# Fourth attention of an eight-stage network: the low part of each weight piece is made by VectorE instead of GpSimd

**Profiler page.** The page is one execution under the profiler, slowest core; times in us unless marked ns, Lnnn a source line. Parts: engine busy times, 40 slices in busy tenths (PEclk is TensorE's granted clock), DMA queues, the critical chain, the costliest instruction groups (busy, mean ns, idle before and its releaser), DMA issues. The chain is left out here.

```text
span 1687.3 us, 23950 instructions
## 1 busy us (share of the span) xinstructions
PE 1451.0 (86%) x8012; PEld 989.1 (59%) x8012; DVE 1046.0 (62%) x2533; ACT 709.3 (42%) x1390; POOL 531.0 (31%) x755
## 2 busy tenths in 40 slices
PE   6899996799999889867777679878889999986997
PEld 3656564455555474443333457446678767874796
DVE  4676764522222494558888433769999999984323
ACT  3454541211111131068898321157667776761110
POOL 2121210100000101011111132558878998852111
PEclk9999998799999999975555689989999999997999
DMA  5000001233333002039999855311200120004792
GB/s 213 1 0 0 0 0 40 69 88 87 87 87 87 22 1 60 19 65 183 183 183 182 230 170 167 102 57 51 70 26 26 33 70 13 1 2 155 263 323 73
DMA packets 185836, 147.13 MB, mean 87 GB/s; under 512 B 143532, under 2 KB 161804, under 8 KB 183436
## 3 DMA queue, kind: packets, MB, share of 16 engines
q1 hardware_dynamic: 177852, 108.54, 25.9%
q0 software_dynamic: 5728, 33.95, 5.8%
q10 hardware_dynamic: 2160, 3.41, 0.7%
HBM read 97.50 MB, written 12.71 MB: 65 GB/s over the span
## 5 line engine op out<-in xcount | busy, mean ns | idle before, releaser
L2576 POOL TENSOR_SCALAR qs<-qs,neg_mean,rstdh 128x128 f32<-128x128 f32 x384 | 219.8, 588 | 3.4
L909 PE MATMUL psum<-xT,wgu 128*128 128x512 f32 x384 | 174.6, 598 | 2.2 <-PEq L855 2.2
L3170 DVE TENSOR_REDUCE m<-psum 128x1 f32<-128x1024 f32 x128 | 152.1, 1220 | 34.8 <-PE psum L3094 32.9
L3140 ACT ACTIVATE pi<-psum,nb,sq 128x1024 uint16<-128x1024 f32 x128 | 153.2, 1201 | 22.2 <-POOL nb L3158 21.1
L942 DVE TENSOR_TENSOR hT<-psum,silu 128x512 f32<-128x512 f32 x48 | 33.2, 692 | 183.0 <-ACT silu L932 183.0
L251 POOL TENSOR_TENSOR rstd<-ve,mhalf 128x4 f32<-128x4 f32 x14 | 14.4, 1027 | 390.5 <-DVE ve L233 390.5
L932 ACT ACTIVATE silu<-psum 128x512 f32<-128x512 f32 x48 | 28.7, 597 | 217.2 <-PE psum L909 217.2
L909 PEld LDWEIGHTS psum<-xT,wgu 128*128 128x128 f32 x384 | 73.7, 192 | 75.7 <-issue 73.3
L3094 PE MATMUL psum<-kT,qT 64*128 64x512 bf16 x256 | 77.6, 605 | 26.0 <-ACT pi L3140 22.3
L1981 POOL TENSOR_TENSOR rstdh<-veh,mhalf 128x4 f32<-128x4 f32 x40 | 40.3, 1008 | 184.1 <-DVE veh L1890 184.1
L920 PE MATMUL psum<-wd,hT 128*128 128x256 f32 x384 | 90.8, 379 | 0.4 <-DVE hT L947 0.4
(11 more groups left out here) (401 smaller groups left out, 3184.8 us busy)
## 6 DMA issues: line engine op xcount, KB each, us to landing
experts<-in_L_w SPq DMA_DIRECT2D x16, 608.0 KB, 7.3
wgu<-in_L_gu SPq DMA_DIRECT2D x30, 256.0 KB, 2.7
by_row<-L_comb SPq DMA_DIRECT2D x16, 384.0 KB, 4.3
by_row<-L_comb SPq DMA_DIRECT2D x16, 256.0 KB, 4.6
raw<-in_L_wproj SPq DMA_DIRECT2D x8, 512.0 KB, 3.6
L_outs<-xg SPq DMA_DIRECT2D x31, 128.0 KB, 3.2
v<-L_values ACTq DMA_DIRECT2D x13, 256.0 KB, 2.7
wd<-in_L_dn SPq DMA_DIRECT2D x24, 128.0 KB, 2.5
```

The lines of the kernel that those rows point to most:

```text
L909: last = nc.tensor.matmul(c.psum[:, 2 * half + side, :], wgu[:, u, k, side * P:(side + 1) * P], c.xT[:, k, half * HALF:(half + 1) * HALF], ...
L2576: last = g.tensor_scalar(part, part, neg_mean[:, n % 2, col:col + 1], rstd[:, n % 2, col:col + 1], ALU.add, ALU.mult)
L3140: nc.scalar.activation(pi[:, h % RING2, :], c.psum[:, 2 * ((i * H + h) % 3):2 * ((i * H + h) % 3) + 2, :].rearrange("p b n -> p (b n)"), A ...
L3170: g.tensor_reduce(m[:, h:h + 1], c.psum[:, 2 * ((i * H + h) % 3):2 * ((i * H + h) % 3) + 2, :], XY, ALU.max).then_inc(max_ready, 1)
```

**Starting point.**

| what | before |
|---|---|
| time, median of three runs | 1691.22 us (1690.99 to 1693.28) |
| the profiled execution, its time and its span | 1689.06 us, 1687.3 us |
| PE, DVE, ACT, POOL busy over the span | 86%, 62%, 42%, 31% |
| PE, DVE, ACT, POOL busy from 1120 to 1520 us (400 us: the rounds) | 353.6, 368.7, 269.8, 335.2 us |
| granted clock of TensorE in that stretch, by 40 us | 0.83 0.92 0.86 1.00 1.00 1.00 1.00 1.00 1.00 0.91 |
| start of the 32 rounds on GpSimd (the first operation of `normalise`) | 1122.8 to 1495.0 us |
| distance of those starts, prepared rounds that also quantise (5, 7, 9) | 15.9 us |
| the same, prepared rounds that do not (4, 6, 10, 13, 14, 17 to 22) | 12.3 us |
| the same, rounds 15 and 16, not prepared | 9.9 us |
| the same, rounds 25 to 30, not prepared | 10.6 us |

**Task.**

```python
def _fp8_linear_pertensor(x, wq, w_scale, in_scale):
    xq = _div_clamp_fp8(x, in_scale)            # x / scale, clipped to 448, bf16, fp8 and back
    return jnp.einsum('bsi,oi->bso', xq * in_scale, wq) * w_scale
...
ln_out = _ln(hidden_states, ln_w, ln_b)
q = _ln(_fp8_linear_pertensor(ln_out, wq, wq_scale, q_in_scale).reshape(b, s, g, hpg, d), qln_w, qln_b)
k = _ln(_fp8_linear_pertensor(ln_out, wk, ...).reshape(b, s, g, d), kln_w, kln_b)
v = _fp8_linear_pertensor(ln_out, wv, ...).reshape(b, s, g, d)
core = _gqa(q, k, v)                            # softmax attention, d = 128
qx = _ln(_fp8_linear_pertensor(ln_out, wqx, ...), qxln_w, qxln_b)
kx, vx = jnp.split(cond @ w_kv_x.T, 2, axis=-1) # kx through _ln
xout = _gqa(qx, kx, vx)
catq = _div_clamp_fp8(jnp.concatenate([core, xout], axis=-1), proj_smooth)
return jnp.einsum('bsi,oi->bso', catq, wproj) * (proj_in_scale * proj_w_scale)
```

**Change tried.** The function `low_part` goes from GpSimd's program to VectorE's, word for word but for the engine that waits. GpSimd made the low part of round i's piece after `normalise(i)`; VectorE makes it in its round i+1, between the softmax of tile i-1 (`normalise_probs`) and the second group of head statistics. The low parts of the first two pieces stay on GpSimd.

```diff
@@ gpsimd
                 for i in range(NS):
                     normalise(i)
-                    if prepared_in(i) is not None:
-                        low_part(prepared_in(i))
@@ vector
+                def low_part(n):
+                    dve.wait_ge(hi_done, n + 1)
+                    g.tensor_tensor(weights.target(n, 1), weights.staged(n), weights.target(n, 0).bitcast(F32),
+                                    ALU.subtract).then_inc(lo_done, 1)
@@ vector, for i in range(NS + 4)
                     if live(i - 2):
                         normalise_probs(i - 2)
+                    if prepared_in(i - 1) is not None:
+                        low_part(prepared_in(i - 1))
                     if live(i):
                         variance(i, 1)
                         variance(i, 2)
```

**Outcome.** Change in run time: -0.82%.

| what | before | after |
|---|---|---|
| time, median of four runs each, beside each other | 1692.16 us (1690.99 to 1693.28) | 1678.49 us (1677.04 to 1682.52) |
| ratio of the times, 95% interval | | 0.9918 [0.9905, 0.9932] |
| the profiled execution, its time and its span | 1689.06 us, 1687.3 us | 1679.35 us, 1677.1 us |
| first and last round start on GpSimd, and the distance | 1122.83, 1495.03: 372.2 us | 1126.71, 1486.57: 359.9 us |

The kernel is 13.7 us faster, and 12.3 us of that is seen between the first and the last round start.

A forecast was written before the change was run, and what follows sets the result against it. VectorE and GpSimd were taken to bound each other, VectorE alone binding prepared rounds afterwards. Eleven rounds giving 11 us and seven quantising ones 5 us made 16 us less: 1675 us, range 1668 to 1683.

The forecast's parts named there:

- the hold-up and not GpSimd's load: Fourth attention's rounds: VectorE's tensor-tensor operations stand still during GpSimd's low part, each costing VectorE about 2 us of stall.
- The size of the subtraction: VectorE's 18 new subtractions of 128x1024: 1.3 us each, 1.54 at most, estimated from 0.77 us for 128x512.
- VectorE bounds a steady prepared round: Prepared rounds after the change: 9.94 + 1.3 = 11.25 us in place of 12.25, above TensorE's 10.6 us.
- The rounds that do not quantise, late in the stage: Part of the eleven prepared rounds without quantising, bound by VectorE at 11.25 instead of 12.25 us; all eleven give 11 us.
- The first eleven rounds: Holds the seven prepared rounds that also quantise, VectorE's too: 2.05 - 1.3 = 0.75 us gained each, 5 us.
- no new wait: At VectorE's moved subtraction: the high part is done before VectorE comes, and the weights are wanted rounds later.
- within its slack: GpSimd beside VectorE's subtraction: held up some 1.3 us, which its slack covers, 9.15 + 1.3 = 10.45 us.
- The other side: Stalls from GpSimd's other operations stay, 1.3 us added to all 18 rounds: +23 us, 1714 us; slower given 0.04.

**Why the prediction was right.**

The change takes the time down by 13.7 us, from 1692.16 to 1678.49 us, and 16 us was forecast, with a range that holds the result. **The main cause of the gain:** GpSimd's subtraction with two inputs, 128x1024 in 2.37 us, held VectorE up for 2.2 us each time on average, in twelve of the eighteen rounds at the 128x24 operation (of the head statistics) from which GpSimd's own next round is released, so the two engines waited for each other in turn. On VectorE the same subtraction costs 1.2 to 1.3 us and makes GpSimd's normalisation longer by 0.9 us (6.79 to 7.73), which GpSimd has to spare in a steady round. Steady prepared rounds, those in which a weight piece is prepared, fell from 12.27 to 11.02 us.

- *That it is the hold-up and not GpSimd's load.* This is shown. With the low part in ten rounds replaced on GpSimd by single-input work of the same length (2.44 us) the rounds took 10.93 us instead of 12.27, and VectorE's 128x24 operation 0.38 us instead of 2.23. Its load in that place was the same, and the kernel took 1679.92 us. The load is a small second part: with the subtraction nearly taken off both engines in the same ten rounds, rounds 17 to 22 took 10.5 us, so that of the 1.8 us which a low part on GpSimd costs such a round the hold-up makes 1.3 and the load 0.5. In reverse, when GpSimd ran an idle subtraction on other data beside the changed kernel, the rounds took 13.20 us instead of 11.02, and the kernel 1710.82 us. The Trainium skill, in "SBUF — State Buffer", section "Who interferes with whom", says that a VectorE instruction with two SBUF inputs contends with a GpSimd one that reads SBUF, and that the second one blocks fully. By that rule VectorE's statistics and reductions, with one input, should pass unhindered and its two-input operations not. The trace of before agrees: beside GpSimd's low part eight statistics took 0.27 us each and a reduction 0.69 us, as elsewhere, and 18 two-input operations took 1.8 to 3.1 us, where they take 0.2 to 0.8 us. It does not show that the first to start wins: in eight of the 18 rounds VectorE's operation had started 0.25 to 0.27 us before the low part, beside GpSimd's operation ahead of it, and was held to the low part's end all the same.
- *The size of the subtraction.* 1.3 us was estimated from one half as wide; it takes 1.20 to 1.31 us. That VectorE bounds a steady prepared round then, which was forecast at 11.25 us, is shown too: such rounds take 11.02 us, and 12.40 us with each subtraction made twice (1701.12 us in all).
- *The rounds that do not quantise, late in the stage.* The prediction's sum gave 1.0 us for each. From round 11 to round 24, with eight prepared rounds, 148.7 us became 140.4 us: 8.3 us, where 8 was forecast.
- *The first eleven rounds.* This is the term that was mis-sized. Seven of these rounds also quantise the input on VectorE, and the sum gave 0.75 us for each of them and 1.0 us for rounds 4, 6 and 10, together 8.3 us. From round 0 to round 11, 148.8 us became 144.8 us: 4.0 us. VectorE's work did fall as forecast, its busy time in this part from 137.8 to 129.8 us. But half of that came back as waiting, and the step that failed is that there would be no new wait. Rounds 5, 7 and 9 gained a little more than forecast (15.92 to 14.93 us), but the first four rounds gained 1.3 us where 3.0 was forecast, rounds 4, 6 and 10 went from 12.26, 12.26 and 12.29 us to 12.48, 11.43 and 12.67 us, and round 8 from 11.58 to 12.11 us.

These are VectorE's waits from the start of round 0 to that of round 11, in us.

| VectorE waited for | before | after |
|---|---|---|
| TensorE's scores | 2.2 | 4.7 |
| ScalarE's copies of the projected heads | 2.9 | 3.6 |
| TensorE's output projection | 0.3 | 1.2 |
| ScalarE's exponentials | 1.1 | 1.1 |
| together | 6.5 | 10.6 |

The largest piece lies at the start, in round 1: the wait for the first scores rose from 1.63 to 3.49 us. VectorE came to them 1.2 us earlier, counted from the start of round 0. The scores came 0.7 us later, since they need the heads that GpSimd normalises, and VectorE's new subtraction held one of these operations:

```profile
1131.64 1.20 DVE L2622 TENSOR_TENSOR wp<-raw,wp 128x1024 fp32r<-128x1024 f32 x1
1131.67 1.50 POOL L2576 TENSOR_SCALAR qs<-qs,neg_mean,rstdh 128x128 f32<-128x128 f32 x1
```

It took 1.50 instead of 0.45 us, and the first transpose of these heads on TensorE began 6.5 instead of 5.5 us after the start of round 0. So the forecast that GpSimd's hold-up would stay within its slack holds in the steady rounds and not here. Rounds 0 and 1 together went from 25.31 to 25.76 us, where a gain of 1.5 us was forecast; this is 2.0 us of the missing 4.3 us.

In rounds 6, 8 and 10, each behind a quantising one, TensorE is the bound: after the change it was busy 11.34 of 11.43, 12.04 of 12.11 and 12.61 of 12.67 us. In a quantising round it stands still until ScalarE has emptied PSUM, and ScalarE waits for VectorE: in round 9 TensorE stood still for 3.3 us and ScalarE for 3.4 us, before and after. That TensorE has work to make up afterwards, so that a faster VectorE only waits for it there, fits these numbers, but no run tried it.

In round 10 a further part is TensorE's clock. Behind the stop of 3.3 us in round 9 the granted clock from 1250 to 1260 us was 1.00 before and 0.83 after (0.50, its lower level of 1.2 GHz, from 1256 to 1258 us), and the output projection there took 3.51 us instead of 2.12 us. These are the windows of that stretch (PE, PEld, DVE, ACT, POOL busy, PEclk), and the projection, first before, then after:

```profile
1250.00:1260.00 10.00, 6.62 (x57) 5.81 (x57) 9.76 (x26) 6.52 (x12) 6.93 (x9) 1.00 0.18 52
1254.88 2.12 PE L2417 MATMUL psum<-wp,attnT 128*128 128x256 f32 x16
```

```profile
1250.00:1260.00 10.00, 6.69 (x38) 6.00 (x37) 9.34 (x29) 4.50 (x8) 5.56 (x9) 0.83 0.18 52
1255.60 3.51 PE L2417 MATMUL psum<-wp,attnT 128*128 128x256 f32 x16
```

That accounts for 1.4 us at this one place, which is as much as round 10 missed. It is not shown to be an effect of the change: over the whole of rounds 0 to 10 the granted clock was 0.90 before and 0.89 after, and it fell in other quantising rounds before the change too (0.80 in round 5, where it was 0.89 after).

- *The other side.* It was feared that the stalls come from GpSimd's other operations and stay. They did not: the longest 128x24 operation fell from 2.67 to 0.32 us, although GpSimd's other operations stayed.
- *What bounds the rounds next.* With the subtraction nearly taken off VectorE in the ten late rounds, the kernel took 1673.24 us and rounds 17 to 22 took 10.40 to 10.60 us, with TensorE working without a gap. So of VectorE's 1.3 us only about 0.6 us a round is still to be had.

**What to carry to other kernels.**

An operation that looks cheap on a little-used engine can cost more through what it holds up on a busy one. Before dividing work between GpSimd and VectorE, look for VectorE operations with two inputs in SBUF whose time jumps (here from 0.18 to 2.23 us and from 0.77 to 2.82 us) while GpSimd runs a long one with two inputs, and count the excess as part of GpSimd's price. Where a stage alternates between heavy and light rounds, work out the gain of a light round behind a heavy one, and that of the first rounds while the pipeline fills, on its own: there another engine was the bound, and half of what VectorE saved went into waiting (8.0 us of work less, 4.0 us of time).

**What the runs showed of the hardware that was not expected.**

- Four GpSimd subtractions of 128x256, one behind the other, held VectorE's 128x24 operation for the whole group, 2.82 us, instead of letting it in after the first (about 0.7 us); it was so, with this operation or with the softmax probabilities, in 17 of 18 rounds. In the one round where VectorE had two-input operations on 128x1024 in that place, the engines took turns, and VectorE lost 0.3 to 0.4 us. Who started first does not tell the cases apart: in seven of the 17 VectorE's operation, too, had started 0.25 us before the group. What does, no run here shows. Five single-input operations of 128x128 in the same place, 2.44 us together, let it in within 0.38 us. The Trainium skill, in "SBUF — State Buffer", section "Who interferes with whom", speaks of the pair of ports as taken for a whole instruction; with several two-input ones in a row the measured hold-up lasted for all of them.
- GpSimd's own two-input power operation of 128x12, 2.27 us, held up nobody: in 27 rounds of the kernel before, VectorE's two-input operation on 128x1024 bf16 began 1.6 us into it, while it still had 0.66 us to run, and took its usual 0.69 us; in rounds 2 and 3 one lay wholly inside it, with 0.69 us too. By the rule just named they would have been held; the measurement decides.
- The exchange goes both ways, in proportion: the twelve single-input operations of GpSimd's normalisation took 5.2 us with no two-input work of VectorE beside them, and 5.8, 6.8, 7.7 and 8.7 us with 1.2, 2.2, 3.2 and 4.6 us of it (the kernel with single-input work in the low part's place, the kernel before, the kernel after, and the one with each subtraction made twice).
